# An eight-core Trainium2 kernel of a gated convolution block and a quantised MLP: spectral products summed in pairs, gamma and beta folded into the projection

## What was changed

- The products of a transform are taken as pairs. ScalarE copies the real part from PSUM into a bf16 buffer in SBUF; VectorE takes re\*C and re\*I from that copy, im\*I and im\*C from PSUM, and then the difference and the sum of the pairs; the inverse multiplies two sums instead of four products (4 matmuls of 512 columns instead of 8).
- gamma is multiplied into W_in in SBUF, chunk by chunk (the v part on VectorE, the x1 and x2 parts on ScalarE). Before that, TensorE multiplies beta, spread over 128 rows, with the unscaled weights (16 matmuls for each of the three parts), adds b_in, and the sum becomes the bias row. The passes over the transposed tile for gamma and beta go.
- The x1 and x2 bias rows are made later (before `proj_v(7)` and in step 2), the output bias row earlier. The addition of the output bias to the residual (`xadd`) is done one tile a step. The weight stream's buffers 2 to 4 are first loaded once all four bias rows are multiplied.

```diff
@@ TensorE
+        def row_beta(g):
+            i = pair("row", g)
+            e.wait_ge(beta_set, 1) if g == 0 else e.wait_ge(win_in[g], 128)
+            for c in range(8):
+                if g == 0:
+                    e.wait_ge(wv_in[c], 16)
+                for h in range(2):
+                    mm = e.matmul(half(i, h), beta_b[:, c * 128:(c + 1) * 128],
+                                  Wg[g][:, c * D + h * 512:c * D + (h + 1) * 512],
+                                  start=(c == 0), stop=False)
+                mm.then_inc(beta_mm, 1)
...
         def proj_v(j):
             if j == 0:
-                e.wait_ge(win_in[0], 128)
-            e.wait_ge(xg_set, j + 1)
+                e.wait_ge(wg_set[0], 8)
+            e.wait_ge(*xnT_ready(j))
...
         def inverse(kind, j, ready, n, done):
-            for k, w in enumerate(("i1", "i2", "ni1", "i2")):
+            for k, w in enumerate(("i1", "i2")):
                 e.wait_ge(ready, n + k + 1)
                 for h in range(2):
                     mm = e.matmul(half(i, h), wf[w], Pb[k][:, s], ...)
...
+        row_beta(0)
         proj_v(0)
         turn_xn(2)
+        row_bias(0)
...
         proj_v(6)
+        row_beta(1)
+        row_bias(1)
         proj_v(7)
         for i in range(1, NALL):
             forward1(i)
             proj_x1(i)
+            if i == 2:
+                row_beta(2)
+                row_bias(2)
@@ VectorE
+        def scale_wv():
+            for c in range(8):
+                w = Wg[0][:, c * D:(c + 1) * D]
+                e.tensor_scalar(w, w, gamma_s[:, c:c + 1], None, OP.mult)._wait_ge(
+                    beta_mm, c + 1).then_inc(wg_set[0], 1)
         def take_xnT(j):
-            e.tensor_tensor(xnT_b(j)..., psT[slot["t1", j]]..., gamma_s (broadcast), OP.mult)
+            e.tensor_scalar(xnT_b(j)[:], psT[slot["t1", j]][:, 0:D], 1.0, None, OP.mult)
...
         def products(k, j):
-            for m, (part, tab) in enumerate(((0, 0), (0, 1), (1, 1), (1, 0))):
-                i = slot["f%d%s" % (k + 1, ("re", "im")[part]), j]
-                e.tensor_tensor(Pb[m][:], ps[i][:], Ktab[k][tab][:], OP.mult)
+            C, I = Ktab[k]
+            im = ps[slot["f%dim" % (k + 1), j]]
+            e.tensor_tensor(Pb[2][:], im[:], I[:], OP.mult)._wait_ge(mm, 2 * n)
+            e.tensor_tensor(Pb[1][:], Pb[0][:], I[:], OP.mult)._wait_ge(copied, n)
+            e.tensor_tensor(Pb[0][:], Pb[0][:], C[:], OP.mult)
+            e.tensor_tensor(Pb[3][:], im[:], C[:], OP.mult)
+            e.tensor_tensor(Pb[0][:], Pb[0][:], Pb[2][:], OP.subtract)
+            e.tensor_tensor(Pb[1][:], Pb[1][:], Pb[3][:], OP.add)
@@ ScalarE
+        def scale_w(g):
+            for c in range(8):
+                w = Wg[g][:, c * D:(c + 1) * D]
+                e.activation(w, w, ACT.Identity, scale=gamma_s[:, c:c + 1])._wait_ge(
+                    beta_mm, 8 * g + c + 1).then_inc(wg_set[g], 1)
+        def copy_re1(j):
+            e.activation(Pb[0][:], ps[slot["f1re", j]][:], ACT.Identity)._wait_ge(
+                f1_mm, 2 * j - 1).then_inc(re1_set, 1)
...
         for j in range(LEAD):
             ln1(j)
+        scale_w(1)
+        copy_re1(1)
+        copy_re1(2)
+        scale_w(2)
         for i in range(3, NALL):
             first, end = jobs_of(i)
+            copy_re1(i)
             if i >= 5:
                 ln2(i - 3)
             if i == 17:
                 quant1(0)
+            mid = (first + end) // 2
+            work(first, mid)
+            copy_re2(i - 1)
+            if i == 17:
                 for n in range(3):
                     w2_sign(n)
-            mid = (first + end) // 2
-            work(first, mid)
             if LEAD <= i + 2 < NALL:
                 ln1(i + 2)
             work(mid, end)
             if LEAD <= i + 2 < NALL:
                 take_xnT(i + 2)
@@ GpSimd
-        def beta_head(j): ...
-        def gamma_beta(j): ...
...
-        for j in range(NHALO, 6):
-            xadd(j)
+        xadd(NHALO)
         for i in range(3, NALL):
             work(first, mid)
-            if LEAD <= i + 1 < NALL:
-                gamma_beta(i + 1)
             if i >= 5:
                 normalise2(i - 3)
             work(mid, end)
-            if i + 3 >= 6 and i + 3 <= LEAD - 1:
-                xadd(i + 3)
+            xadd(i)
             if LEAD <= i + 2 < NALL:
                 normalise1(i + 2)
-                xadd(i + 2)
@@ SyncE
-        e.wait_ge(row_mm, 4)
         e.wait_ge(filt_mm, 4)
-        for k in range(5):
+        load(0)
+        load(1)
+        e.wait_ge(row_mm, 4)
+        for k in range(2, 5):
             load(k)
```

More of the change, by code:

```diff
@@ L97, in build_nc @@
     ones_row = A("ones_row", [1, 128], BF16)
-    trig = A("trig", [128, 7 * 128], BF16)
+    trig = A("trig", [128, 6 * 128], BF16)
     ident = A("ident", [128, 128], BF16)
@@ L154, in build_nc @@
     sine = A("sine", [128, 768], F32)
+    beta_b = y2T
     ar.cur = o_stg
@@ L219, in build_nc @@
     wf = {n: trig[:, i * 128:(i + 1) * 128]
-          for i, n in enumerate(("f1a", "f2a", "f1b", "f2b", "i1", "i2", "ni1"))}
+          for i, n in enumerate(("f1a", "f2a", "f1b", "f2b", "i1", "i2"))}
     def half(i, h):
@@ L227, in build_nc @@
     phase_in, row_ld, small_in, kT_in = sem("phase_in"), sem("row_ld"), sem("small_in"), sems("kT_in", 2)
-    win_in = sems("win_in", 3)
+    wv_in, win_in = sems("wv_in", 8), sems("win_in", 3)
+    gb_in, orow_ld = sem("gb_in"), sem("orow_ld")
+    beta_set, beta_mm, wg_set = sem("beta_set"), sem("beta_mm"), sems("wg_set", 3)
     wo_in = sem("wo_in")
@@ L246, in build_nc @@
         "cc_set", "row_set", "trig_set", "k_set", "v_raw", "v_set"))
+    G1_set, G2_set = sem("G1_set"), sem("G2_set")
+    re1_set, re2_set = sem("re1_set"), sem("re2_set")
     x1_set, x2_set, P1_set, P2_set, y1_set, y2_set, r_set = (sem(n) for n in (
@@ L299, in build_nc @@
     ring = [("filt", 0), ("filt", 1), ("t1", 0), ("filt", 2), ("filt", 3), ("t1", 1), ("row", 0),
-            ("v", 0), ("t1", 2), ("v", 1), ("row", 1), ("t1", 3), ("v", 2), ("row", 2), ("t1", 4),
-            ("v", 3), ("row", 3), ("t1", 5), ("v", 4), ("t1", 6), ("v", 5), ("t1", 7), ("v", 6),
-            ("v", 7)]
+            ("v", 0), ("t1", 2), ("v", 1), ("t1", 3), ("row", 3), ("v", 2), ("t1", 4), ("v", 3),
+            ("t1", 5), ("v", 4), ("t1", 6), ("v", 5), ("t1", 7), ("v", 6), ("row", 1), ("v", 7)]
     for i in range(1, NALL):
         ring += [("f1re", i), ("f1im", i), ("x1", i)]
+        ring += [("row", 2)] if i == 2 else []
         ring += [("t2", i - 2)] if i >= 4 else []
@@ L317, in build_nc @@
     ring_tail = {slot[use]: use for use in ring[-4:]}
+    row_nth = {0: 1, 3: 2, 1: 3, 2: 4}
     def read_out(kind, j):
         return {
-            "row": (row_set, j + 1), "filt": (k_set, j + 1), "v": (v_raw, j + 1),
+            "row": (row_set, row_nth.get(j, 0)), "filt": (k_set, j + 1), "v": (v_raw, j + 1),
             "x1": (x1_set, j), "x2": (x2_set, j - 1),
-            "f1re": (P1_set, 4 * j - 2), "f1im": (P1_set, 4 * j),
-            "f2re": (P2_set, 4 * j - 6), "f2im": (P2_set, 4 * j - 4),
+            "f1re": (re1_set, j), "f1im": (P1_set, 4 * j),
+            "f2re": (re2_set, j - 1), "f2im": (P2_set, 4 * j - 4),
             "i1": (y1_set, j), "i2": (y2_set, j - 1), "o": (r_set, j - 1),
@@ L375, in pair, with row_bias @@
             return slot[kind, j]
-        def row(g):
+        def row_beta(g):
             i = pair("row", g)
             if g == 0:
+                e.wait_ge(beta_set, 1)
+            else:
+                e.wait_ge(win_in[g], 128)
+            for c in range(8):
[6 more added lines that the diff above has]
+                mm.then_inc(beta_mm, 1)
+        def row_bias(g):
+            if g == 3:
+                i = pair("row", g)
+                e.wait_ge(orow_ld, 16)
+            else:
+                i = slot["row", g]
+            if g == 0:
                 e.wait_ge(ones_set, 2)
-                e.wait_ge(row_ld, 32)
+                e.wait_ge(row_ld, 16)
             for h in range(2):
@@ L384, in row @@
                     orow_in[:, h * 512:(h + 1) * 512]
-                mm = e.matmul(half(i, h), ones_row[:], src, start=True, stop=True)
+                mm = e.matmul(half(i, h), ones_row[:], src, start=(g == 3), stop=True)
             mm.then_inc(row_mm, 1)
@@ L454, in proj_x1 @@
             if j == 1:
-                e.wait_ge(win_in[1], 128)
+                e.wait_ge(wg_set[1], 8)
             project("x1", j, 1, x1_mm)
@@ L459, in proj_x2 @@
             if j == NHALO:
-                e.wait_ge(win_in[2], 128)
+                e.wait_ge(wg_set[2], 8)
             project("x2", j, 2, x2_mm)
@@ L473, in forward1 @@
             if j == 1:
-                e.wait_ge(trig_set, 3)
+                e.wait_ge(trig_set, 2)
                 e.wait_ge(v_set, 2)
@@ L490, in inverse @@
                     mm = e.matmul(half(i, h), wf[w], Pb[k][:, s], start=(k == 0),
```

(112 more changed lines are left out.)

## What the kernel has to compute

```python
# x: (4, 4096, 1024); each core takes 2048 rows of one sequence
def layernorm(x): return (x - mean(x)) / sqrt(var(x) + 1e-5)

# attention-like block
xn   = layernorm(x) * gamma + beta
proj = xn @ W_in + b_in                    # 1024 -> 3072: v, x1, x2
y    = v
for k, xi in ((k0, x1), (k1, x2)):         # causal convolution, 128 taps per channel
    y = conv(y, k) * xi
a = x + (y @ W_out + b_out)
x = layernorm(x + a)

# feed-forward block with ternary weights
def bitlinear(x, norm_w, w):               # rmsnorm, 8-bit rounding of rows, w -> {-1, 0, 1} / scale
    return quant(rmsnorm(x, norm_w)) @ ternary(w).T
h = act_scale * relu(bitlinear(x, norm1_w, w1))**2 + act_bias   # 1024 -> 4096
x = layernorm(x + bitlinear(h, norm2_w, w2))                    # 4096 -> 1024
```

## Where the time went without the edit

| | before |
|---|---|
| median of 3 runs | 938.5 us (929.14 to 939.53) |
| the profiled execution's own time | 938.31 us |
| its span on the slowest core (core 4) | 936.8 us |
| spans of all cores | 915.2 to 936.8 us |
| busy PE / DVE / ACT / POOL, share of the span | 94% / 72% / 64% / 31% |
| HBM traffic | 102.51 MB read, 14.69 MB written |

### One profiled run, no edit

One profiled execution on the slowest core, in us unless ns is written; L12 is line 12 of the kernel. 1 busy time (PEld: TensorE's weight loads), 2 busy tenths in 40 slices (PEclk: granted clock), 3 DMA queues, 4 the chain that ended last, 5 costly groups with the idle time before them and its releaser, 6 DMA issues.

```text
span 936.8 us, 13246 instructions; the slowest of 8 cores (915.2 to 936.8 us)
## 1 busy us (share of the span) xinstructions
PE 878.5 (94%) x4550; PEld 418.2 (45%) x4588; DVE 672.2 (72%) x848; ACT 595.0 (64%) x939; POOL 289.8 (31%) x300
## 2 busy tenths in 40 slices
PE   4789999999999999997599999999999999999996
PEld 1344444444444444443244444444544444444443
DVE  1859888777777776875658777777878777777862
ACT  4533376666676646539757666866677666866673
POOL 6355013333677767415311111211111211211110
PEclk9899999999999999998799999999999999999998
DMA  9999677767777777765201000000100000100001
GB/s 191 219 239 241 199 222 222 217 228 212 222 215 218 207 224 226 212 196 157 82 1 35 15 32 23 35 34 12 34 24 35 13 35 23 35 34 12 23 23 45
DMA packets 36880, 109.38 MB, mean 117 GB/s; under 512 B 4928, under 2 KB 7120, under 8 KB 36432
## 3 DMA queue, kind: packets, MB, share of 16 engines
q1 hardware_dynamic: 31104, 99.83, 34.7%
q0 software_dynamic: 4848, 8.67, 5.9%
q10 hardware_dynamic: 864, 0.04, 0.1%
HBM read 102.51 MB, written 14.69 MB: 125 GB/s over the span
## 4 chain that ended last, share of the span: by engine, by line
PE 57%; ACT 17%; issue 10%; DMA 7%; DVE 5%; POOL 3%; SPq 0%; ACTq 0%; POOLq 0%; DVEq 0%
PE ps L402 14%; PE ps L548 14%; PE ps L526 12%; PE ps L490 5%; PE ps L501 4%; ACT sqj L1033 4%; ACT xq2T L973 4%; PE ps L409 2%; PE ps L469 2%; DMA Wg<-W_in 2%; PE ps L468 2%; DMA stg<-w_t 2%; ACT r1s L1028 2%; ACT xpsq L1005 1%; ACT r1s L1022 1%
## 5 line engine op out<-in xcount | busy, mean ns | idle before, releaser
L526 PE MATMUL ps<-wq,xq1T 128*128 128x512 fp8e4 x1024 | 233.8, 385 | 0.7 <-DVE Pb L708 0.7
L1206 POOL TENSOR_SCALAR t2f<-r1s,asab 128x1024 f32<-128x1024 f32 x64 | 78.8, 1232 | 378.1 <-ACT r1s L1028 378.1
L526 PEld LDWEIGHTS ps<-wq,xq1T 128*128 128x128 bf16 x1024 | 100.7, 99 | 120.7 <-issue 7.1
L402 PE MATMUL ps<-Wg,xnT 128*128 128x512 bf16 x608 | 146.7, 393 | 6.1 <-POOL xnT L1174 2.2
L801 DVE TENSOR_TENSOR t2f<-t2f,nw2r 128x1024 f32<-128x1024 f32 x64 | 79.8, 1247 | 92.5 <-ACT sqj L1033 92.5
L1022 ACT ACTIVATE r1s<-ps,ch 128x1024 f32<-128x1024 f32 x64 | 71.3, 1114 | 89.8 <-PE ps L526 89.8
L548 PE MATMUL ps<-wq2a,xq2T 128*128 128x512 fp8e4 x512 | 115.7, 379 | 0.6 <-ACT xq2T L973 0.6
L548 PE MATMUL ps<-wq2b,xq2T 128*128 128x512 fp8e4 x512 | 113.1, 379 | 0.0
L402 PEld LDWEIGHTS ps<-Wg,xnT 128*128 128x128 bf16 x624 | 62.0, 101 | 82.0 <-issue 30.4
L981 ACT ACTIVATE stg<-stg 128x1024 f32<-128x1024 f32 x64 | 66.9, 1046 | 35.5 <-DMA stg<-w_t 35.1
L803 DVE TENSOR_REDUCE am<-t2f 128x1 f32<-128x1024 f32 x64 | 78.1, 1220 | 2.2
(11 more groups left out here) (128 smaller groups left out, 1261.3 us busy)
## 6 DMA issues: line engine op xcount, KB each, us to landing
stg<-w_t SPq DMA_DIRECT2D x128, 512.0 KB, 7.7
out<-outb SPq DMA_DIRECT2D x16, 512.0 KB, 2.6
xr<-x_own SPq DMA_DIRECT2D x15, 512.0 KB, 10.2
Wg<-W_in POOLq DMA_DIRECT2D x24, 256.0 KB, 28.2
sc_xp<-xpo SPq DMA_DIRECT2D x16, 256.0 KB, 8.5
xp<-sc_xp SPq DMA_DIRECT2D x16, 256.0 KB, 2.6
Wo<-W_out POOLq DMA_DIRECT2D x8, 256.0 KB, 19.0
sc_w<-kept SPq DMA_DIRECT2D x16, 128.0 KB, 3.9
```

Of the source, the lines that this page charges most:

```text
L402: mm = e.matmul(half(i, h), xnT_b(j)[:, c * 128:(c + 1) * 128], Wg[g][:, c * D + h * 512:c * D + (h + 1) * 512], start=(c == 0), stop=(c = ...
L526: mm = e.matmul(half(i, h), xq1T[t % 2][:, dc * 128:(dc + 1) * 128], wq1[:, o:o + 512], start=(dc == 0), stop=(dc == 7))
L1206: e.tensor_scalar(t2f[c][:], r1s[c % 2][:], asab[:, 0:1], asab[:, 1:2], OP.mult, OP.add)._wait_ge(relu2_set, u + 1).then_inc(h_set, 1)
```

## Timing with the edit

Change in run time: +0.66%.

The changed kernel takes 939.3 us (median of 19 runs) where the kernel before takes 935.6 us (19 runs beside it). The ratio is 1.0066, with a 95% interval of 1.0042 to 1.0091: slower by two thirds of a per cent, some 6 us.

The account below looks back on a forecast made before the run. TensorE was taken to bound the steps: 29 us saved less 7 for beta rows leaves 22, and 22 - 4 - 2 - 4 - 1 = 11 us faster. Predicted 926 us, range 905 to 940.

Parts of the forecast that it names:

- TensorE's saving: In the 33 inverses: 4 matmuls fewer in each, 132 at 0.22 us, 29 us off TensorE.
- The head: Before the regular steps: 7 us for beta matmuls, about 2 for a delayed projection, some 4 behind ScalarE's weight passes.
- two beta rows: In the head: of 48 added beta matmuls, the 32 lying in full TensorE stretches cost 7 us.
- the first projection: In the head: the gamma pass over the v weights delays it by about 2 us.
- steps 2 and 3: In the head: eight ScalarE weight passes (8 us) stand ahead of the third copy; TensorE loses some 4 us.
- I give back 4 us: In the steps: ScalarE's copies between weight jobs waiting for DMA, and some 8% more stream bandwidth, cost 4 us.
- The tail: Ahead of the feed-forward stage: it hangs on weights from DMA and gives back 1 us.
- The way to slower that was named: VectorE's bf16 passes in the steps take 1.21 us too; about 950 us; slower by over 1% had chance 0.15.

## Review

### Why the prediction was wrong

The forecast was 926 us, 11 us faster; the kernel became 6 us slower (ratio 1.0066). The main cause: the products in pairs shorten TensorE's step, but the copy on ScalarE that they need closes a ring of engines that each work in a fixed order (transform, copy, weight pieces, load, rounding on GpSimd, bias addition, normalisation, transpose). It takes 23.8 us a turn, in the turn that was followed, once the weight pieces pass through GpSimd. From step 11 on a step takes 22.7 us where TensorE's work alone would allow about 20 (an estimate: 21.6 us in the kernel with the folding alone, whose TensorE has no gap, less 8 matmuls of 0.22 us), and the 13 us by which the head grew are not paid back. In sum: 13 us lost by step 4, 10 us won from there to step 11, 3 us lost to step 17, and nothing after it, which makes some 7 us in these traces against 6 by the ratio. With two delays taken out of that ring (the normalisation ahead of the bias addition, four store buffers instead of two) the same change has steps of 20.2 us there and takes 920.7 us, ratio 0.9929 (0.9906 to 0.9952). How much of this gain four buffers would bring to the kernel before was not run.

- **TensorE's saving was right in size where it was free to act.** The sum had 8 matmuls of 0.22 us fewer a step, 1.7 us. Steps 4 to 11 went from 20.2 to 18.8 us, and by step 11 the changed kernel was 3.4 us behind the kernel before, from 13 at step 4.
- **The head was right in sum, in part by luck.** Forecast: 7 us for two beta rows, 2 for the first projection, 4 in steps 2 and 3. Measured: step 4 comes 13 us later (117.6 against 104.4 us). The first projection did start 2.2 us later (30.4 against 28.2 us on core 2), and step 3 has a gap of 2.9 us. Not foreseen was a gap of 3.5 us behind a normalisation on VectorE (below); it is about what the four shorter inverses ahead of step 4 should have saved (3.5 us, an estimate from 16 matmuls of 0.22 us). The folding without the pairs reaches step 4 at 114.8 us, and the pairs without the folding at 112.5 us: the two do not simply add.
- **The failing step was the term "I give back 4 us"** for ScalarE's copies between weight jobs and for the weight stream. It took the copies as load (17 of 20 us) and the stream as a question of bandwidth. The load fitted (40 of 47 us busy) and DMA moved 282 GB/s for a while. What did not fit was the length of the ring: over steps 11 to 17 it took the expected gain of some 10 us and 3 us more, so the term measured some 14 us there. In the kernel before, ScalarE waited for TensorE once in a late step, for the transposed tile, with some 5 us to spare (20.6 us in four waits on core 0 between 240 and 330 us); the copies add two waits for TensorE's transforms in the midst of the weight pieces. With the pairs alone, gamma and beta still on GpSimd, the ring is closed by that pass of 4.4 us, the late steps take 27.7 us, and the kernel 961.7 us (ratio 1.0411). With the folding alone they take 21.6 us, and TensorE has no gap between 141 and 328 us.
- **The bias addition was not weighed at all.** It stands ahead of the normalisation with 2.1 us in each late step of the changed kernel. With the normalisation first, the late steps fall from 22.7 to 21.3 us and step 17 comes 8.5 us earlier; yet the same move in the kernel before, made alone, costs about 2 us in all (ratio 1.0020). An order is harmless until the ring it lies in is the longest thing.
- **The stores.** In steps 15 and 16 ScalarE waits for DMA to empty its two buffers. The kernel before had these waits too (21 us on core 0 between 325 and 395 us), in slack. With the ring shortened by the turned order alone they became 4.9 us of TensorE's time on core 0, and the kernel stayed at 927.3 us (ratio 1.0036).
- **The tail.** The forecast gave back 1 us for the stretch ahead of the feed-forward stage. From step 17 on both kernels take some 545 us, so it cost nothing that shows.
- **The way to slower that was named did not happen.** The bf16 passes were to run at 1.21 us if they were no faster than those from PSUM. They take 0.68 us, as estimated (0.65), except where GpSimd holds them up (then 1.5 us, and group means of 0.68 to 0.82). The trace agrees with the Trainium skill, page "VectorE: DVE Perf Modes", section "The perf-mode tier table", that a two-tensor pass over bf16 in SBUF is about twice as fast as one that reads PSUM (here 0.68 against 1.22 us for 1,024 elements).

### What to carry to other kernels

When work is moved to an engine with slack, follow the order of that engine from the new wait to the next thing the bottleneck needs, through DMA and back, and add up one turn: if it is near the step, each small item in it (an order, a pair of buffers) can cost up to its full length in every step. A saving on the bottleneck engine shortens what hides such a ring, so waits that were free before must be priced again. Judge the parts of a change separately in each stage: here the price in the head, the gain in the early steps and the loss in the late steps nearly cancelled, and two small edits decided the sign.

### What the runs showed of the hardware

GpSimd and VectorE hold each other up. The groups of instructions between 60 and 440 us, first of the kernel before (core 4; cores 0 and 3 have the same 1.20 us in their late steps), then of the changed one:

```profile
L1167 POOL TENSOR_SCALAR xpo<-xr,ln 128x1024 bf16<-128x1024 f32 x14 | 16.8, 1199 | 32.7 <-ACT ln L944 32.7
```

```profile
L1250 POOL TENSOR_SCALAR xpo<-xr,ln 128x1024 bf16<-128x1024 f32 x14 | 25.1, 1794 | 75.5 <-ACT ln L996 75.5
```

The same pass on GpSimd grew from 1.20 to 1.79 us on average, and to 2.2 us where it meets VectorE's passes with both inputs in SBUF. The other way round it is worse. In the changed kernel's head, on core 2, the bias additions stand earlier, and meet a normalisation on VectorE that takes 0.8 to 0.9 us elsewhere:

```profile
47.64 0.87 DVE L703 TENSOR_SCALAR xn<-xr,ln 128x1024 bf16<-128x1024 f32 x1
...
51.04 4.99 DVE L703 TENSOR_SCALAR xn<-xr,ln 128x1024 bf16<-128x1024 f32 x1
51.26 4.22 POOL L1257 TENSOR_TENSOR xr<-xr,bo 128x1024 f32<-128x1024 f32 x2
56.18 0.64 PE L437 MATMUL ps<-ident,xn 128*128 128x128 bf16 x8 [3.46 <-DVE xn L703]
```

It ends only after both additions have ended, and TensorE waits 3.5 us for it. The Trainium skill, page "SBUF — State Buffer", section "Who interferes with whom", says that the two engines share a pair of ports under an exclusive lock, that VectorE's passes with two SBUF inputs and its two-port modes contend for it, and that the loser blocks for the whole instruction. The trace agrees, and shows more: the one that loses can be held through two instructions of the other.

With the pairs alone the first step shows the same. GpSimd adds the bias to five tiles from 73.5 us on (core 0), and VectorE's bf16 passes beside it take up to 2.60 us instead of 0.68:

```profile
73.46 12.29 POOL L1219 TENSOR_TENSOR xr<-xr,bo 128x1024 f32<-128x1024 f32 x5
76.12 2.60 DVE L713 TENSOR_TENSOR Pb<-Pb,K0C 128x1024 bf16<-128x1024 bf16 x1
81.39 1.01 PE L492 MATMUL ps<-Pb,trig 128*128 128x512 bf16 x2 [5.16 <-DVE Pb L715]
```

This wait of 5.2 us is most of the 8 us by which that kernel reaches step 4 late, so the ring is not the whole of its loss. No run took this contention away, so its share of the 6 us of the full change is not known; it lengthens GpSimd's part of the ring (in the turn from 285 to 309 us one rounding took 2.01 us where most take 1.12).

After some waits TensorE runs for a while at the lower of its two levels. The sixteen matmuls behind the wait of 4.9 us took 6.5 us instead of 3.6, and in the changed kernel the eight of a transpose took 1.01 us behind waits of 3.3 and 3.0 us, where they took 0.61 us behind one of 1.8 us. On core 2 the windows with such waits show a granted clock of 0.93 and those without 1.00. Not every stretch with waits shows it: core 4 of the same kernel is busy for 42.4 of the 47 us between 281 and 328 us, with waits of up to 2.0 us, at a granted clock of 1.00.
